# Moving the squares of the keys from VectorE to ScalarE, and the transposes ahead of the reciprocal, in a pipelined attention

### Which function is being tuned?

```python
def rmsnorm(x, g, eps=EPS):
    var = jnp.mean(jnp.square(x), axis=-1, keepdims=True)
    return x * jax.lax.rsqrt(var + eps) * g
q = (hidden_states @ Wq).reshape(B, Sq, H, D)
k = (encoder_hidden_states @ Wk).reshape(B, Skv, H, D)
v = (encoder_hidden_states @ Wv).reshape(B, Skv, H, D)
q = rmsnorm(q, gq)
k = rmsnorm(k, gk)
scores = jnp.einsum('bqhd,bkhd->bhqk', q, k) * scale
attn = jax.nn.softmax(scores, axis=-1)
out = jnp.einsum('bhqk,bkhd->bqhd', attn, v)
return out.reshape(B, Sq, H * D) @ Wo
```

### What does the change do?

Keys: ScalarE gets a new step Kq, which squares the projected keys from PSUM into `k_sq`, with a 129th column per head holding the epsilon term; VectorE's Kr becomes one reduction over `k_sq` in place of four fused multiply-and-sum instructions. The bank of K is free after both Kq and Kc. Order: in each iteration TQ and TK stand before R and Rp, where they stood behind them.

```diff
-    opening = "LNA0 CT0 CT1 WK0 K0 WQ0 LNB0 X0 X1 Kc0 Kr0"
+    opening = "LNA0 CT0 CT1 WK0 K0 WQ0 LNB0 X0 X1 Kq0 Kc0 Kr0"
...
     for v in range(-7, U + FIRST_LAG):
         s = v + 2 - FIRST_LAG
-        unit(v, "R", "Rp")
         unit(v + 6, "TQ")
         unit(v + 5, "TK")
+        unit(v, "R", "Rp")
...
-        unit(v + 7, "K", "Kc", first=1)
+        unit(v + 7, "K", "Kq", "Kc", first=1)
...
-        q_sq, k_sq = sb("q_sq", [P, QH, P + 1]), sb("k_sq", [P, QH, P])
+        q_sq, k_sq = sb("q_sq", [P, QH, P + 1]), sb("k_sq", [P, QH, P + 1])
...
                     old = ring[at - 3]
+                    if old[0] == "K":
+                        pe.wait_ge(sem("k_squared"), old[1] + 1)
...
+                elif name == "Kq":
+                    act.wait_ge(filled["K"], n + 1)
+                    if n >= 1:
+                        act.wait_ge(sem("k_summed"), n)
+                    nc.scalar.activation(k_sq[:, :, 0:P], bank[:, :].rearrange("p (h d) -> p h d", d=P), ACT.Square).then_inc(sem("k_squared"), 1)
                 elif name == "Kc":
-                    act.wait_ge(filled["K"], n + 1)
...
                 elif name == "Kr":
-                    dve.wait_ge(sem("k_copied"), n + 1)
+                    if n == 0:
+                        dve.wait_ge(sem("eps_made"), 2)
+                    dve.wait_ge(sem("k_squared"), n + 1)
                     if n >= 2:
                         dve.wait_ge(sem("roots_ready"), n - 1)
-                    for h in range(QH):
-                        key = k_raw[:, n % KEYS, h * P:(h + 1) * P]
-                        last = nc.vector.tensor_tensor_reduce(k_sq[:, h, :], key, key, 1.0, P * EPS, ALU.mult, ALU.add, ss[:, (n + 1) % 2, 1, h:h + 1])
-                    last.then_inc(sem("k_summed"), 1)
+                    nc.vector.tensor_reduce(ss[:, (n + 1) % 2, 1, :], k_sq[:, :, :], AX.X, ALU.add).then_inc(sem("k_summed"), 1)
```

More of the change, by code:

```diff
@@ L428, in first_order @@
     for word in opening.split():
-        if word[:-1] in ("K", "Kc", "Kr"):
+        if word[:-1] in ("K", "Kc", "Kq", "Kr"):
             unit(int(word[-1]), word[:-1])
@@ L539, in bank_of @@
         def bank_of(name, n, i):
-            fill = ({"Kc": "K", "TQ": "Q", "Qq": "Q"}.get(name, name), n, i)
+            fill = ({"Kc": "K", "Kq": "K", "TQ": "Q", "Qq": "Q"}.get(name, name), n, i)
             if name in ("VT", "VO"):
@@ L861, in _ @@
                 elif name == "Kr":
-                    dve.wait_ge(sem("k_copied"), n + 1)
+                    if n == 0:
+                        dve.wait_ge(sem("eps_made"), 2)
+                    dve.wait_ge(sem("k_squared"), n + 1)
                     if n >= 2:
                         dve.wait_ge(sem("roots_ready"), n - 1)
-                    for h in range(QH):
-                        key = k_raw[:, n % KEYS, h * P:(h + 1) * P]
-                        last = nc.vector.tensor_tensor_reduce(k_sq[:, h, :], key, key, 1.0, P * EPS, ALU.mult, ALU.add, ss[:, (n + 1) % 2, 1, h:h + 1])
-                    last.then_inc(sem("k_summed"), 1)
+                    nc.vector.tensor_reduce(ss[:, (n + 1) % 2, 1, :], k_sq[:, :, :], AX.X, ALU.add).then_inc(sem("k_summed"), 1)
                 elif name == "Qr":
-                    if n == 0:
-                        dve.wait_ge(sem("eps_made"), 1)
                     dve.wait_ge(sem("q_squared"), n + 1)
@@ L915, in _ @@
                                     fill=1.0, base=0, pattern=[[-1, P]], channel_multiplier=1).then_inc(sem("ident_made"), 1)
-            nc.gpsimd.memset(q_sq[:, :, P:P + 1], P * EPS).then_inc(sem("eps_made"), 1)
+            for squares in (q_sq, k_sq):
+                nc.gpsimd.memset(squares[:, :, P:P + 1], P * EPS).then_inc(sem("eps_made"), 1)
             pool.wait_ge(sem("half_made"), 1)
```

### What did one profiled run look like?

One profiled execution on the slowest core, in us unless ns is written; L12 is line 12 of the kernel. 1 busy time (PEld: TensorE's weight loads), 2 busy tenths in 40 slices (PEclk: granted clock), 3 DMA queues, 4 the chain that ended last, 5 costly groups with the idle time before them and its releaser, 6 DMA issues. The chain is left out here.

```text
span 1221.9 us, 23065 instructions
## 1 busy us (share of the span) xinstructions
PE 1145.5 (94%) x7139; PEld 1013.5 (83%) x7139; DVE 879.5 (72%) x2761; ACT 704.2 (58%) x1989; POOL 642.4 (53%) x659
## 2 busy tenths in 40 slices
PE   5769999989997999999999899999999988999998
PEld 4558887878886888888888798998989977889987
DVE  5789999999997767434332357576686878787857
ACT  4678978978986443222222277666565654556542
POOL 4689988988997531000000006776579676224430
PEclk9899999999999999999999999999999999999999
DMA  5756655655655305981000004343344355314434
GB/s 172 227 136 157 164 139 139 163 142 143 156 154 132 96 2 163 324 241 69 0 1 1 10 10 148 124 125 123 105 135 135 121 165 202 96 57 118 126 113 165
DMA packets 146599, 152.62 MB, mean 125 GB/s; under 512 B 23625, under 2 KB 134738, under 8 KB 146098
## 3 DMA queue, kind: packets, MB, share of 16 engines
q1 hardware_dynamic: 143074, 141.86, 40.7%
q0 software_dynamic: 3408, 9.34, 2.1%
HBM read 54.65 MB, written 46.18 MB: 83 GB/s over the span
## 5 line engine op out<-in xcount | busy, mean ns | idle before, releaser
L97 PE MATMUL bank<-wvo_hi,pc_hi_a 128*128 128x256 f32 x512 | 143.9, 281 | 5.5 <-DVE pc_lo_a L1210 5.4
L1620 ACT ACTIVATE act_g_f<-bank 128x512 f32<-128x512 f32 x64 | 38.2, 598 | 191.4 <-PE bank L99 191.4
L1681 DVE TENSOR_TENSOR hid_f<-act_g_f,bank 128x512 f32<-128x512 f32 x64 | 44.0, 687 | 143.1 <-ACT act_g_f L1620 143.1
L99 PE MATMUL bank<-wvo_hi,pc_lo_a 128*128 128x256 f32 x512 | 143.7, 281 | 0.0
L98 PE MATMUL bank<-wvo_lo,pc_hi_a 128*128 128x256 f32 x512 | 143.3, 280 | 0.0
L139 POOL TENSOR_TENSOR rstd<-mv,half 128x4 f32<-128x4 f32 x12 | 12.2, 1019 | 248.6 <-DVE mv L134 248.6
L783 ACT ACTIVATE probs_a<-bank,nbias_a,roots_a 128x128 f32<-128x128 f32 x256 | 113.7, 466 | 0.0
L97 PEld LDWEIGHTS bank<-wvo_hi,pc_hi_a 128*128 128x128 f32 x512 | 96.6, 189 | 13.8 <-DVE pc_lo_a L1210 8.3
L935 POOL TENSOR_TENSOR roots_a<-ss_a,half 128x8 f32<-128x8 f32 (+1 forms) x65 | 105.5, 1623 | 0.6 <-DVE ss_a L867 0.3
L1150 ACT ACTIVATE probs_a<-probs_a,nmin_a 128x128 f32<-128x128 f32 x256 | 99.6, 392 | 5.7 <-DVE nmin_a L1194 5.3
L708 PEld LDWEIGHTS bank<-k_turned_a,q_a 128*128 128x128 f32 x512 | 64.2, 193 | 45.9 <-issue 28.9
(11 more groups left out here) (307 smaller groups left out, 3952.4 us busy)
## 6 DMA issues: line engine op xcount, KB each, us to landing
rows_in<-blank_f SPq DMA_DIRECT2D x8, 2193.0 KB, 20.9
q_turned_a<-q_blocks_a SPq DMA_DIRECT2D x128, 128.0 KB, 2.6
k_turned_a<-k_blocks_a SPq DMA_DIRECT2D x128, 128.0 KB, 2.6
turned_a<-blocks_a SPq DMA_DIRECT2D x128, 128.0 KB, 2.6
staged<-blocks_a SPq DMA_DIRECT2D x32, 512.0 KB, 2.6
turned_a<-staged SPq DMA_DIRECT2D x128, 128.0 KB, 2.9
xs_raw_f<-rows_in SPq DMA_DIRECT2D x39, 129.0 KB
y_tok_f<-rows_out SPq DMA_DIRECT2D x4, 1024.0 KB, 10.1
```

What stands on the lines that cost most here:

```text
L97: nc.tensor.matmul(out, w[0], x[0], start=start, stop=False)
L99: return nc.tensor.matmul(out, w[1], x[0], start=False, stop=stop)
L1681: nc.vector.tensor_tensor(hid[:, i % 2, :], act_g[:, i % 2, :], u_bank[i % 2][:, :], ALU.mult).then_inc(sem("up_read"), 1)
```

### How fast was the old version?

| | |
|---|---|
| time, median of 3 runs | 1223.63 us (1221.06 to 1224.76) |
| profiled execution, own time / span | 1223.63 us / 1221.9 us |
| busy over the span: PE, DVE, ACT, POOL | 94%, 72%, 58%, 53% |
| squares and sums of keys, DVE L867, window 40 to 400 us | 236 reductions, 55.7 us, and 236 accumulator reads, 19.0 us |
| sum of the queries' squares, DVE L875, same window | 60 times, 40.1 us, mean 669 ns |
| copy of the keys, ACT L769, same window | 58 times, mean 600 ns |
| POOL L961, same window | 62 times, mean 1292 ns |

### Did it help?

New time over old: 1.0247, so slower.

The changed kernel takes 1253.36 us (1252.45 to 1256.56, four runs) against 1224.2 us (1221.06 to 1226.19) for the kernel before: 29 us more, a ratio of 1.0247 with a 95% interval of 1.0225 to 1.0269. In the two profiled executions (that of the changed kernel was a few us shorter than its timed runs, whose spans are 1250.6 us and more) the span grows from 1221.9 to 1247.8 us, 25.9 us; the last scaling Rp starts at 419.6 us where it started at 393.5, 26.1 us later. All of the loss is in the first attention.

A forecast was written before the change was run, and what follows sets the result against it. GpSimd was taken to set the first attention's pace, its unit going from 5.1 to about 6.05 us; 35 us more between first and last Rp, plus a few us for bubbles at group changes, gave 1261 us, between 1246 and 1275.

The forecast's parts named there:

- Main cause: First attention: TK, waiting for KH, precedes R, so GpSimd idles about 0.9 to 0.95 us a unit; period 5.1 to 6.05.
- The relief of VectorE: First attention: 0.6 us a unit leaves VectorE, winning back most of the 13.3 us that Rp waited for R.
- room for it on ScalarE: First attention: ScalarE takes the 0.6 us a unit of squares, having 8 us of 60 idle.
- strongest counter-case of the prediction: If TK did not hold R: average interval toward 5.2 us, time about 1211 us; given little, 0.03 for faster.
- the sum: First to last Rp start: 343.4 us becomes 378, with 59 iterations at 6.05 us and four at 5.3; 35 us more.
- the drain: End of the first attention: the last four iterations, which have no TK, take 5.3 us each.
- the bubbles: First attention: group changes that still leave bubbles add a few us to the 35.
- Units that were already long: First attention: VectorE's extra work for the norms, part of the 5.45 us average interval, now hides in its slack.
- One row: Timeline before the change: R has ended by the time KH has begun, and Rp starts the moment KH ends.

### Why was the prediction right on the size and the cause, and where it missed?

**Main cause, right.** The change costs 29 us, 1224.2 to 1253.36, because TK (VectorE's transpose of the scaled keys) now stands ahead of the reciprocal R. TK waits for KH, GpSimd's scaling of the keys, and GpSimd's next work behind KH is Rp, the scaling of the probabilities, which needs R. The prediction was that GpSimd would stand idle through TK, R and the hand-overs, 0.90 to 0.95 us a unit. Measured: 0.88 or 0.89 us at 52 of 58 waits, and a plain unit (one with no work for the norms in it) of 6.03 us where it was 5.11. With the order moved alone, squares left on VectorE, the kernel took 1258.57 us, 1.031 times the kernel before, so this is enough for all of the loss. With TK put back behind R and TQ, the transpose of the queries, left ahead of it, squares on ScalarE, the unit fell to 5.55 us and the time to 1235.26 us: the place of TK is what closes the ring (a chain of steps on several engines that comes back to its start one unit later). Each engine takes its steps in the order of the list. The Trainium skill, "PSUM — Partial Sum Buffer", section "Engine vs sequencer instructions", says that the queues of ScalarE, VectorE and GpSimd are strict FIFO, and the trace agrees: in the changed kernel TK starts 0.03 us after the end of KH and R only behind it, though VectorE had stood idle for 0.61 us before TK and the exponentials that R needs had ended at 203.90 us, 1.6 us before TK began.

**The relief of VectorE, wrong.** The prediction took the move of the squares as a gain by itself: 0.6 us a unit less on VectorE, and room for it on ScalarE, which had 8 us of 60 idle. With the squares alone the kernel took 1233.38 us, 1.0096 times the kernel before. The step that failed is reading idle time as room. Most of that idle time was not in the plain units. These are ScalarE's two largest waits in the kernel before, 120 to 240 us, of some 16 us of idle time (us in total, times, longest):

```profile
ACT q_sq_a L764 <- DVE q_blocks_a L848: 9.0, 7, 2.1
...
ACT pc_hi_a L795 <- PE bank L99: 3.6, 15, 0.2
```

Seven waits for TQ make up 9.0 us; a plain unit has one wait of 0.24 us, for the bank of C (the product of probabilities and context, on TensorE), and that wait lies inside a ring: the exponentials' end lets TensorE do S (the scores) and C, C lets ScalarE take the high part of its bank (Ch), then come the key work and the next exponentials. The square was put between Ch and the exponentials, adding 0.50 us to a ring of about 5.05 (an estimate, 5.55 less 0.50), and 5.55 us was the unit. The test of it left ScalarE's work whole and moved the copy of the keys from that stretch to behind the exponentials: the unit went back to 5.12 us and the time to 1218.28 us, with ScalarE busy 58.56 of 60 us. So the strongest counter-case of the prediction, about 1211 us if TK did not hold R, would not have come true either: with TK behind R it was 1233.38 us. Its working was also off: 63 intervals shorter by 0.25 us are 15.8 us, which gives about 1208.

**Why the miss did not spoil the sum.** These rings do not add up; the longest sets the pace. In the changed kernel the ring through TK is 6.03 us and hides ScalarE's, 5.55. Moving the copy behind the exponentials there too left the unit at 6.03 us and the time at 1250.27, beside 1253.36. Taken alone the two halves cost 0.96% and 3.1%, together 2.5%.

**What the squares gave back.** With the order moved, taking the fused squares off VectorE did help, 6.19 to 6.03 us a unit, and not by VectorE's time, since VectorE waits for KH in both. Two small GpSimd steps got shorter: NB, the bias, 308 to 202 ns and RT, the roots, 1690 to 1636 ns in the median, together 0.16 us. NB starts 0.03 us into the fused square-and-sum, whose two inputs are both the keys in SBUF, where it takes 0.31 us; 0.05 us into the plain reduction it takes 0.20. In the same kernel, with the order moved alone, the ten NBs that ran beside a plain reduction or the split of C out of PSUM took 0.20 us too, and the 51 beside the fused step 0.31 in the median. The Trainium skill, "SBUF — State Buffer", section "Who interferes with whom", says that a VectorE instruction with two SBUF inputs contends with a GpSimd instruction that reads SBUF, and that one with at most one SBUF input, outside VectorE's two-port modes, does not. These durations agree, but no run varied the number of inputs by itself, so this cause is argued from the overlap and not shown. Overlap alone is not enough either: in the kernel before, RT ran beside the fused steps too, but began ahead of them, and kept its 1636 ns:

```profile
202.43 1.64 POOL L935 TENSOR_TENSOR roots_a<-ss_a,half 128x8 f32<-128x8 f32 x1
...
203.09 0.28 DVE L867 CUSTOM_DVE_ANT_0 k_sq_a<-k_raw_a 128x128 f32<-128x128 f32 x1
```

**The size, a little high.** The sum was 35 us for the stretch from the first to the last Rp, and measured are 373.4 - 343.4 = 30.0 us. The term that was mis-sized is the drain: it put 59 intervals at 6.05 and four at 5.3 us, 378 us. Measured, the first 58 took 354.7 us, 3.8 us more than at 6.05, which is the size of the bubbles for which the prediction added 2.6 us; the last five took 18.7 us, 8.6 us less than the sum gave them. The kernel before drained as fast, 19.0 us for its last five. One amount stays open: the first Rp stood at 46.2 us in the changed kernel's profile and 50.1 before. First starts lie from 45.0 to 50.8 us in the seven profiles, and with the copy moved the change has 50.8, so that is not laid to the change.

**Units that were already long.** The gain of the old order was smaller than 0.92 us times 63, because some of its units took 5.93, 6.77 and 7.04 us with the work for the norms, against 6.02, 6.16 and 6.07 us in the changed kernel. The prediction counted on this and it held: the slack inside the longer ring takes that work up. GpSimd's idle time says the same: in that stretch it rose by 40.1 us before Rp, 13.3 to 53.4, but fell from 12.1 to 5.3 us before NB and from 3.6 to 0.8 us before the roots of the layer norms, which leaves 30.5 us. One row was read loosely: R had not ended when KH began but 0.07 us later (204.22 against 204.15 us), still 0.97 us before KH ended, so nothing hangs on it.

### What carries over to other kernels?

Before moving a step in an in-order list, follow what it waits for and what waits behind it on each engine: if engine A's last step feeds the moved one and A's next step needs what now stands behind it, A gets an idle gap in every round. Sparing the other engine work did not shorten the gap here: it was 0.88 us with the squares on either engine. Idle time of an engine, averaged over a window, is not room: ask in which rounds it falls, whether a ring passes through it, and between which two steps the new work goes. If the ring through that engine is the longest, behind the step that others wait for is the place to try. Cost each ring as a sum and take the longest, not the sum of what is added.

### What did the runs show of the hardware that was not expected?

A tiny GpSimd instruction on 128x4 elements had a median of 308 ns where it began together with a fused two-input VectorE instruction and 202 ns beside a plain reduction, 0.1 us in every unit of about 6. The roots on 128x8 elements had a median of 1690 ns where they began within such an instruction, and 1636 ns where the fused instructions came only after their start. In the fastest kernel of these runs, 1218.28 us, ScalarE was busy 58.56 of 60 us.
